# Cross attention of a decoder block: mask by an identity product, maxima and subtraction by VectorE from PSUM, plain fp32 scores and projections

**Trace summary.** How to read it: one execution, slowest core, us unless ns; L and a number is a source line. 1 busy time by engine, 2 the same in 40 slices (tenths; PEclk the granted TensorE clock), 3 DMA queues, 4 the chain that set the end, 5 groups by cost and what they waited for, 6 DMA issues and landing times.

```text
span 759.1 us, 15584 instructions
## 1 busy us (share of the span) xinstructions
PE 630.1 (83%) x5411; PEld 460.9 (61%) x5411; DVE 538.6 (71%) x1197; ACT 407.5 (54%) x751; POOL 472.7 (62%) x618
## 2 busy tenths in 40 slices
PE   3485979999999998897988979898998888899940
PEld 2462426575765756465564648575756677899940
DVE  8474577888878887877878866868677463666528
ACT  1115555656576564554745574766566633455524
POOL 1110252767768687786876845767677777676655
PEclk9676889999999998899989999999999998999975
DMA  4456557586784964726436475747324395498328
GB/s 170 91 122 223 123 154 175 159 216 141 209 199 139 224 153 107 185 64 162 102 96 151 144 193 157 178 153 184 104 78 155 122 305 169 148 316 294 100 81 268
DMA packets 103918, 123.61 MB, mean 163 GB/s; under 512 B 10102, under 2 KB 79870, under 8 KB 103841
## 3 DMA queue, kind: packets, MB, share of 16 engines
q1 hardware_dynamic: 98432, 113.76, 54.1%
q0 software_dynamic: 4544, 8.47, 3.3%
q10 hardware_dynamic: 864, 0.39, 0.2%
HBM read 74.76 MB, written 48.35 MB: 162 GB/s over the span
## 4 chain that ended last, share of the span: by engine, by line
PE 47%; DVE 21%; issue 8%; POOL 7%; DMA 6%; ACT 6%; SPq 3%; ACTq 0%; DVEq 0%; POOLq 0%
PE small L645 9%; DVE max_a L1130 7%; PE small L577 6%; PE sums L496 6%; PE big L342 3%; DMA k_stack<-parts_dram 3%; PE big L482 3%; PE big L344 3%; PE big L343 3%; DVE fold_w L1378 2%; PE small L563 2%; DVE buffer L1201 2%; PE big L458 2%; POOL buffer L1571 1%; ACT key_or_y L760 1%
## 5 line engine op out<-in xcount | busy, mean ns | idle before, releaser
L1130 DVE TENSOR_REDUCE max_a<-big 128x4 f32<-128x1024 f32 x100 | 119.2, 1218 | 52.1 <-PE big L458 52.1
L851 ACT ACTIVATE probs<-big 128x1024 f32<-128x1024 f32 x112 | 108.5, 1031 | 63.8 <-PE big L482 63.6
L1579 POOL TENSOR_TENSOR buffer<-buffer,rec_b 128x1024 f32<-128x1024 f32 x32 | 60.9, 1905 | 65.7 <-DVE rec_b L1221 65.7
L1616 POOL DMA_INDIRECT xs_dram<-xn,slots x64 | 64.9, 1015 | 50.0 <-DVE slots L1290 35.4
L496 PE MATMUL sums<-probs,v_cols 128*32 128x256 f32 x1024 | 84.9, 405 | 3.4 <-DVE max_a L1130 3.1
L1571 POOL TENSOR_TENSOR buffer<-buffer,max_b 128x1024 f32<-128x1024 f32 x32 | 61.0, 1905 | 29.4 <-DVE max_b L1205 29.2
L577 PE MATMUL small<-buffer 128*128 128x128 f32 x512 | 62.9, 282 | 0.9 <-DVE buffer L1230 0.9
L577 PEld LDWEIGHTS small<-buffer 128*128 128x128 f32 x512 | 60.1, 196 | 4.1 <-issue 4.0
L645 PE MATMUL small<-setup_or_hidden 128*128 128x128 f32 x432 | 55.6, 283 | 3.0 <-ACT setup_or_hidden L913 1.1
L645 PEld LDWEIGHTS small<-setup_or_hidden 128*128 128x128 f32 x432 | 51.9, 197 | 5.9 <-ACT setup_or_hidden L913 3.4
L458 PE MATMUL big<-k_stack,q_stack 48*128 48x256 bf16 x400 | 41.4, 287 | 13.6 <-DMA k_stack<-parts_dram 11.1
(11 more groups left out here) (280 smaller groups left out, 1792.7 us busy)
## 6 DMA issues: line engine op xcount, KB each, us to landing
fold_gh<-w_dram SPq DMA_DIRECT2D x18, 512.0 KB
setup_or_hidden<-w SPq DMA_DIRECT2D x27, 322.0 KB
buffer<-a_all SPq DMA_DIRECT2D x16, 512.0 KB, 6.1
buffer<-u_all SPq DMA_DIRECT2D x16, 512.0 KB, 6.6
u_all<-buffer SPq DMA_DIRECT2D x30, 256.0 KB, 3.8
parts_dram<-parts SPq DMA_DIRECT2D x32, 192.0 KB, 2.4
q_stack<-parts_dram SPq DMA_DIRECT2D x32, 192.0 KB, 4.9
k_stack<-parts_dram SPq DMA_DIRECT2D x32, 192.0 KB, 5.6
```

The lines of the kernel that those rows point to most:

```text
L851: eng.activation(probs[u % NPROB][:, :, :].rearrange("p h s -> p (h s)"), big.at("key", b, u)[:, :], ACT.Exp, scale=SCALE_A).then_inc(sem[ ...
L1130: eng.tensor_reduce(max_a[:, m, h0:h0 + 4].rearrange("p (a half) -> p half a", half=2), big.at("max", b, u)[:, :].rearrange("p (half a t) ...
L1579: eng.tensor_tensor(s_b[:, m, :, :], s_b[:, m, :, :], rec_b[:, m, :].unsqueeze(2).to_broadcast([P, NX, T2]), ALU.mult).then_inc(sem["p_b"], 1)
L1616: eng.indirect_dma_start(xs_dram, bass.IndirectOffsetOnAxis(ap=slots[:, b, at:at + 1], axis=0), xn3[b % 2][:, m, :], None, bounds_check=NE ...
```

**Timings so far.**

- time of three runs, us: 759.87 median (757.27 to 760.54)
- profiled execution: its time, its span, us: 761.09, 759.1
- TensorE products busy, us: 630.1 (83%)
- VectorE busy, us: 538.6 (71%)
- GpSimd busy, us: 472.7 (62%)
- ScalarE busy, us: 407.5 (54%)
- mean granted TensorE clock: 0.917

**Task.**

```python
def _L0_xattn_ref(query, key, value, mask, Wq, bq, Wk, bk, Wv, bv, Wo, bo):
    q, k, v = ...                       # 16 heads of 64
    scores = jnp.einsum('bhqd,bhkd->bhqk', q, k) / jnp.sqrt(jnp.float32(DK))
    m = mask[:, None, :, :] == 0
    scores = jnp.where(m, jnp.float32(-1e+20), scores)
    attn = jax.nn.softmax(scores, axis=-1)
    attn = jnp.where(m, 0.0, attn)
    ...
x = x + _L0_attn_ref(_layernorm(x, axis=-1), ...)
x = x + _L0_xattn_ref(_layernorm(x, axis=-1), ctx_1024, ctx_1024, mask_BxSxS2_ik1, ...)
x = x + _L0_ffn_ref(_layernorm(x, axis=-1), ...)
```

**Change tried.** The mask becomes a bf16 tile that an identity product adds to the scores in PSUM. VectorE takes the maxima out of PSUM and writes scores minus maxima to SBUF; GpSimd's subtraction falls away. cross_scores and qk become single plain fp32 products, and the split operands and the instructions that make them (on ScalarE, VectorE and GpSimd) are gone. The folded keys of a batch are loaded to two alternating buffers. The warm products, which fill TensorE ahead of certain waits, go from eight to two at each of 20 places.

```diff
@@ -51,7 +51,7 @@
 NY = 8
 W2 = FB * D + D + FB
 
-WARM = {"turn_x2": {j: 8 for j in range(5, 10)}, "rank": {j: 8 for j in range(0, 5)}, "turn_p": {j: 8 for j in range(0, 10)}}
+WARM = {"turn_x2": {j: 2 for j in range(5, 10)}, "rank": {j: 2 for j in range(0, 5)}, "turn_p": {j: 2 for j in range(0, 10)}}
 
 LATE = sum(BESIDE.values()) - BESIDE[NB] + 2
 
@@ -192,15 +191,14 @@
     attn_t = sb("attn_t", [P, S])
     x2, xn2 = sb("x2", [P, ST, D]), sb("xn2", [P, ST, D])
     x2_bo = [sb(f"x2_bo_{n}", [P, ST, D]) for n in range(2)]
-    x2t_hi, x2t_lo = sb("x2t_hi", [P, S], F32R), sb("x2t_lo", [P, S], F32R)
+    x2t = sb("x2t", [P, S])
     stats_b, moments_b = sb("stats_b", [P, 2, ST, 6]), sb("moments_b", [P, 2, ST, 2])
     rstd_b = sb("rstd_b", [P, 2, ST])
     buffer0, buffer1 = sb("buffer0", [P, 4, 1024]), sb("buffer1", [P, 4, 1024])
-    a_b, u_b = buffer0[:, 0, :], buffer0[:, 1, :].rearrange("p (q d) -> p q d", d=D)
+    a_b, u_b = [buffer0[:, 0, :], sb("a_more", [P, NX * T2])[:, :]], buffer0[:, 1, :].rearrange("p (q d) -> p q d", d=D)
     s_b = buffer1[:, 0:2, :].rearrange("p m (h t) -> p m h t", h=NX)
     p_t = buffer1[:, 2:4, :].rearrange("p a n -> p (a n)").rearrange("p (q s) -> p q s", q=NPAIR)
-    a_hi, a_lo = sb("a_hi", [P, NX * T2], F32R), sb("a_lo", [P, NX * T2], F32R)
-    mask_i, mask_neg, any_b = sb("mask_i", [P, ST, T2], I32), sb("mask_neg", [P, ST, T2]), sb("any_b", [P, ST])
+    mask_i, mask_neg, any_b = sb("mask_i", [P, ST, T2], I32), sb("mask_neg", [P, ST, T2], BF16), sb("any_b", [P, ST])
     max_b, rec_b = sb("max_b", [P, ST, NX]), sb("rec_b", [P, ST, NX])
     xn3, x3t = [sb(f"xn3_{n}", [P, ST, DW]) for n in range(2)], sb("x3t", [P, S])
     token_i, token_f = sb("token_i", [P, ST], I32), sb("token_f", [P, ST])
@@ -310,21 +307,21 @@
         "value_side": lambda n: [("val_dve", n + 1)],
         "max": lambda b, u: [("max_a", 8 * b + u + 1)],
         "key": lambda b, u: [("probs", 8 * b + u + 1)],
-        "xs": lambda b, m: [("masked", 2 * b + m + 1)],
+        "xs": lambda b, m: [("sub_b", 2 * b + m + 1)],
         "up": lambda t: [("gelu", t + 1)],
         "sums": lambda b: [("o_cols", b + 1)],
     })
     small = Ring([small0, small1], {
         "vec": lambda: [("vec_rows", 1)],
         "turn_vec": lambda: [("vecs", 1)],
-        "turn_x": lambda b: [("xt_lo", b + 1)],
+        "turn_x": lambda b: [("xt", b + 1)],
         "qk": lambda b: [("rest", b + 1)],
         "v": lambda b: [("v_cols", b + 1)],
         "turn_max": lambda b: [("max_kept", b + 1)],
         "turn_o": lambda b: [("attn", b + 1)],
         "turn_attn": lambda b: [("attn_t", b + 1)],
         "proj": lambda b: [("x2", b + 1)],
-        "turn_x2": lambda b: [("x2t_lo", b + 1)],
+        "turn_x2": lambda b: [("x2t", b + 1)],
         "turn_p": lambda b, k: [(("p_t_act", "p_t")[k % 2], 2 * b + k // 2 + 1)],
         "xo": lambda b: [("x3", b + 1)],
         "turn_x3": lambda b: [("x3t", b + 1)],
@@ -353,7 +350,7 @@
                 return
             ps = for_scores(b, 0)
             for _ in range(WARM[step][b - 1]):
-                eng.matmul(ps[:, 0:2 * P], wqk_hi[:, 0, :], wqk_hi[:, :, :].rearrange("p c n -> p (c n)"),
+                eng.matmul(ps[:, 0:2 * P], wqk[:, 0, :], wqk[:, :, :].rearrange("p c n -> p (c n)"),
                            start=True, stop=True)
 
 
@@ -428,11 +425,11 @@
         def qk(b):
             if not inside(b):
                 return
-            pe.wait_ge("wqk_split", 2)
-            pe.wait_ge("xt_lo", b + 1)
+            pe.wait_ge("wqk", 16)
+            pe.wait_ge("xt", b + 1)
             ps = small.take(pe, "qk", b)
             for c in range(2):
-                last = three_passes(ps[:, c * S:(c + 1) * S], wqk_hi[:, c, :], wqk_lo[:, c, :], xt_hi[:, :], xt_lo[:, :])
+                last = eng.matmul(ps[:, c * S:(c + 1) * S], wqk[:, c, :], xt[b % 2][:, :], start=True, stop=True)
             last.then_inc(sem["qk_ps"], 1)
 
 
@@ -544,13 +541,15 @@
         def cross_scores(b, m):
             if not inside(b):
                 return
-            pe.wait_ge("x2t_lo", b + 1)
-            pe.wait_ge("a_lo", b + 1)
+            pe.wait_ge("x2t", b + 1)
+            pe.wait_ge("a_in", 16 * (b + 1))
+            pe.wait_ge("mask", b + 1)
             ps = for_scores(b, m)
             for k in range(2):
                 cols = slice(k * 512, (k + 1) * 512)
-                last = three_passes(ps[:, cols], x2t_hi[:, m * P:(m + 1) * P], x2t_lo[:, m * P:(m + 1) * P],
-                                    a_hi[:, cols], a_lo[:, cols])
+                eng.matmul(ps[:, cols], x2t[:, m * P:(m + 1) * P], a_b[b % 2][:, cols], start=True, stop=False)
+                last = eng.matmul(ps[:, cols], ident_b[:, :], mask_neg[:, m, :].unsqueeze(1).to_broadcast([P, NX // 2, T2]),
+                                  start=False, stop=True)
             last.then_inc(sem["xs_ps"], 1)
 
         def turn_p(b, k):
@@ -793,23 +792,13 @@
             ac.wait_ge("turn_x3", b - 1)
             apply_b(x3_all[:, b, :, :], xn3[b % 2], 1, b, "xn3")
 
-        def keep_a(b):
-            if not inside(b):
-                return
-            ac.wait_ge("xs_ps", 2 * b)
-            ac.wait_ge("a_lo", b)
-            ac.wait_ge("a_in", 16 * (b + 1))
-            eng.activation(a_hi[:, :], a_b, ACT.Copy).then_inc(sem["a_hi"], 1)
-
         def keep_xt(b):
             if not inside(b):
                 return
             ac.wait_ge("v_ps", b - 1)
+            ac.wait_ge("qk_ps", b - 1)
             ac.wait_ge("turn_x", b + 1)
             eng.activation(xt[b % 2][:, :], small.at("turn_x", b)[:, 0:S], ACT.Copy).then_inc(sem["xt"], 1)
-            ac.wait_ge("qk_ps", b)
-            ac.wait_ge("xt_lo", b)
-            eng.activation(xt_hi[:, :], small.at("turn_x", b)[:, 0:S], ACT.Copy).then_inc(sem["xt_hi"], 1)
 
         def part_qk(b):
             if not inside(b):
@@ -869,7 +858,7 @@
                 return
             ac.wait_ge("xs_ps", 2 * b)
             ac.wait_ge("turn_x2", b + 1)
-            eng.activation(x2t_hi[:, :], small.at("turn_x2", b)[:, 0:S], ACT.Copy).then_inc(sem["x2t_hi"], 1)
+            eng.activation(x2t[:, :], small.at("turn_x2", b)[:, 0:S], ACT.Copy).then_inc(sem["x2t"], 1)
 
         def keep_p(b, k):
             if not inside(b):
@@ -1105,13 +1086,6 @@
             for m in range(ST):
                 last = eng.bn_aggr(moments_a[:, m, :], stats_a[:, m, :])
             last.then_inc(sem["moments_a"], 1)
-
-        def split_xt(b):
-            if not inside(b):
-                return
-            ve.wait_ge("qk_ps", b)
-            ve.wait_ge("xt_hi", b + 1)
-            eng.tensor_tensor(xt_lo[:, :], small.at("turn_x", b)[:, 0:S], f32(xt_hi[:, :]), ALU.subtract).then_inc(sem["xt_lo"], 1)
 
         def rest_qk(b):
             if not inside(b):
@@ -1183,26 +1157,19 @@
                               x_in[b % NX_IN][:, :, :], ALU.add).then_inc(sem["x2"], 1)
             norm_b(x2, 0, b)
 
-        def split_x2(b):
-            if not inside(b):
-                return
-            ve.wait_ge("xs_ps", 2 * b)
-            ve.wait_ge("x2t_hi", b + 1)
-            eng.tensor_tensor(x2t_lo[:, :], small.at("turn_x2", b)[:, 0:S], f32(x2t_hi[:, :]), ALU.subtract).then_inc(sem["x2t_lo"], 1)
-
-        def masked(b, m):
-            if not inside(b):
-                return
+        def take_max(b, m):
+            if not inside(b):
+                return
+            ps = big.at("xs", b, m)[:, :].rearrange("p (h t) -> p h t", h=NX)
+            ve.wait_ge("sub_b", 2 * (b - 1) + m + 1)
+            ve.wait_ge("xs_ps", 2 * b + m + 1)
+            eng.tensor_reduce(max_b[:, m, :], ps, AX.X, ALU.max).then_inc(sem["max_b"], 1)
             ve.wait_ge("turn_p", 4 * b)
-            ve.wait_ge("mask", b + 1)
             for k in range(2):
                 ve.wait_ge(f"u_out_{k}", 64)
-            ve.wait_ge("xs_ps", 2 * b + m + 1)
-            eng.tensor_tensor(s_b[:, m, :, :], big.at("xs", b, m)[:, :].rearrange("p (h t) -> p h t", h=NX),
-                              mask_neg[:, m, :].unsqueeze(1).to_broadcast([P, NX, T2]), ALU.add).then_inc(
-                sem["masked"], 1)
-            ve.wait_ge("masked", 2 * b + m + 1)
-            eng.tensor_reduce(max_b[:, m, :], s_b[:, m, :, :], AX.X, ALU.max).then_inc(sem["max_b"], 1)
+            ve.wait_ge("max_b", 2 * b + m + 1)
+            eng.tensor_tensor(s_b[:, m, :, :], ps, max_b[:, m, :].unsqueeze(2).to_broadcast([P, NX, T2]),
+                              ALU.subtract).then_inc(sem["sub_b"], 1)
 
         def sum_p(b, m):
             if not inside(b):
@@ -1422,13 +1388,11 @@
             if j == -2:
                 for n in range(4):
                     value_keep(n)
-            split_xt(l)
             keep_y(t[0])
             max_keep(a + 1, 0)
             give_slots(c)
             split_s(t[4])
             keep_y(t[1])
-            split_x2(bb)
             keep_p(d, 1)
             place_rows(t[1])
```

(47 more changed lines are left out.)

**Estimate beforehand.** The prediction took TensorE to set the pace where the change acts. Its terms, 29 + 4 + 5 - 11 - 6 - 6 - 7, summed to +8 us; it predicted 768 us, between 750 and 784.

**After the run.** New time over old: 1.0393, so slower.

The changed kernel takes 789.66 us (median of 4 runs, 784.78 to 793.76), the kernel before 760.2 us in the same comparison: a ratio of 1.0393, with a 95% interval of 1.0351 to 1.0435. That is 29.5 us slower, above the forecast range.

What follows compares the result with a forecast made beforehand.

Steps and rivals of the forecast that it cites:

- the price of the held buffer: Cross-score PSUM buffer comes free one VectorE instruction later, where max_scores already waits: 5 us added.
- six warm products fewer at 20 places: TensorE's warm products, 18 us in all: 11 us counted back, since some only filled waits.
- the stacks: GpSimd's subtraction leaves the chain to the stacks, for which TensorE waited 2.7 + 3.9 us: 6 us back.
- longer score products: cross_scores on TensorE, plain fp32 plus identity products: 0.9 us more per call, 29 us over 32 calls.
- 4 for q and k: The q and k products on TensorE grow from 0.7 to about 0.95 us: 4 us over 16 batches.
- TensorE sets the pace: Where the change acts, TensorE's stretches stand almost end to end, with short waits, so added work likely shows.
- relief of other engines would give little: Work removed from VectorE, ScalarE and GpSimd shows only where TensorE waits for it.
- the waits for the splits: The splits of x and x2 fall away, and with them TensorE's waits: 6 us back.
- a freer VectorE and ScalarE: VectorE and ScalarE no longer make the splits of x and x2: 7 us more back.

**Why the prediction was wrong.**

**The cause, outright.** The kernel is 29.5 us slower, and about 20 of these come from one thing: the PSUM buffer of the cross scores comes free one VectorE instruction later, 1.22 us. The identity products cost nearly all the rest, 9.6 us. Plain fp32 scores and projections, with all the splits that fall away, cost nothing by themselves: with that part of the change alone the kernel took 760.4 us beside 760.6. With the identity product added, and VectorE copying the scores out of PSUM first, it took 770.0, and with the buffer given back one instruction later on top, and nothing else, 789.8; the changed kernel took 789.7. In another order the parts divide a little differently: the mask part alone (identity products, maxima and subtraction by VectorE, and with them the late release), in the kernel before, took 784.4 us, which leaves 5.2 for the plain products.

**The step that failed: the price of the held buffer.** The prediction saw that VectorE's addition and maximum turn into a maximum and a subtraction, with nothing gained, and that the buffer comes free one instruction later. It noted that the self-attention scores (max_scores) already wait there, and put 5 us on it without working it out. A place that already waits has no slack: 1.22 us in each of 16 batches would have made 20 us, and the delay alone measured 19.8 (770.0 to 789.8, the latter a median of runs from 783.6 to 792.8). The list of waits before hides how general this was, as it shows three waits, 2.9 us in all. But how little TensorE waited says how small the wait was, not how much slack there was. Before, the first VectorE instruction, the addition, was the last to read PSUM, and TensorE, which runs two more groups of scores and the q and k products in between, came back to the buffer about when it was free: at 265.69 us where the addition ends at 265.64. In the kernel with an early copy the copy ends at 272.16 us and max_scores starts at 272.43. With 0.3 us of slack at most, the longer hold is paid in almost every batch. The trace of the changed kernel shows 16 waits in 15 of the 16 batches, 20.3 us in all. The products behind such a wait start later too: the one that ends at 278.96 us has the next cross scores start at 279.29.

**A second step: the warm products.** The prediction took 11 us off for six warm products fewer at 20 places. Two things were missed. The two that are left are plain fp32, two records each, and take 1.13 us where eight had taken 1.23: the number fell and the time hardly did. And six products fewer are worth nothing here in any case: with two of the old kind the kernel before took 759.1 us (0.999 of its time, 0.9963 to 1.0017), as TensorE then waits, and its mean granted clock falls from 0.91 to 0.86 in the middle of the run.

**A third step: the stacks.** The prediction counted 6 us back because GpSimd's subtraction leaves the way to the stacks of q and k. Their waits did fall, from 15.0 to 8.4 us, but not for that reason: with GpSimd still subtracting they were 7.7 us in the kernel that copies early and 8.6 in the one that gives the buffer back late, and the latter took the time of the changed kernel. With only the warm products cut they were 7.7 us as well, at the time of the kernel before. So a shorter wait for the stacks was here no sign of time saved.

**The products' sizes.** The prediction had 29 us for longer score products and 4 for q and k. It took 0.95 us for a plain product of 512 columns, about four times one of 128 (0.24); it is 0.86 us from start to start, and the identity product 0.22. From the start of a call to the next product the two calls of a batch went from 1.58 and 1.60 us to 2.25 and 2.35, which over 16 batches makes 23 us: 14 for the identity products, which cost 9.6 us of time, and 9 for the plain ones. The q and k products went from 0.92 to 1.06 us in the middle of the run, about 2 us over 16 batches. In the kernel with plain products alone these 11 us stand against 7 us of shorter waits for splits (5.8 to 1.2 us) and stacks (15.0 to 12.5 us) and about 3 us less in the warm products. The Trainium skill's page "FP8 and Floating Point Precision" (section TensorE Precision Notes) has true fp32 take four passes through the array; the trace agrees, with 0.86 to 0.22 us for the same 512 columns.

**What held.** That TensorE sets the pace, that relief of other engines would give little (GpSimd lost 97 us of work and the kernel got slower) and that the waits for the splits would go (from 5.8 to 1.0 us) is in the trace. Whether the 7 us counted for a freer VectorE and ScalarE were there, no run separates. That the time would be longer was right by luck: several terms of the sum were off (products too dear, warm products and the stacks counted as a gain, the buffer at a quarter of its price), and with the products at their measured length, 23 and 2 us for 29 and 4, the forecast of 8 us more would have come out at nothing.

**What to carry to other kernels.**

Between two engines that share a few PSUM buffers, count from the end of the write to the last read, and set it against what the writer has to do until it needs that buffer again: a short wait in the trace can mean that the two are level, not that there is room. The two rows to compare are the end of the last read and the start of the next write (265.64 and 265.69 us here). An instruction that copies out of PSUM first and lets the rest work in SBUF can be worth more than an engine saved; here the kernel that copies, and has GpSimd work 59 us more, is 20 us faster than the changed kernel, though still 9 us slower than the kernel before. And count a change of the number of products in time, not in products: a change of type can undo it.

**What the runs showed of the hardware.**

A release of a PSUM buffer that comes one VectorE instruction (1.22 us) later, with no work added, moved the kernel from 770.0 to 789.8 us. A warm product of 256 columns takes about 0.43 us in plain fp32 (two in 0.87, to the start of what follows) and 0.13 in fp32r (eight in 1.04).
